# Graph attention over a sparse adjacency: loads, searches, roots and the last group's work put in another order

## The chip, the cores and the metric

One NeuronCore of a Trainium2 chip. The time is that of the device for one execution, in microseconds (us), median of several runs. TensorE (PE) multiplies matrices, VectorE (DVE), ScalarE (ACT) and GpSimd (POOL) work on tiles of 128 partitions, SyncE (SP) issues DMAs. Each engine runs its own list of instructions in order; semaphores hold them together.

## The reference

For 4096 rows x and 4096 neighbour rows of width 256, both float32, and a 0/1 adjacency of 4096 x 4096 int32, in which about one entry in a thousand is 1:

```python
h = maximum(layernorm(x), 0)
neib_att = tanh(neigh @ Wn1 + bn1) @ Wn2 + bn2        # hidden width 32
value    = neigh @ Wv + bv                            # width 128
x_att    = tanh(h @ Wx1 + bx1) @ Wx2 + bx2
ws = leaky_relu(x_att @ neib_att.T, 0.01)
ws = softmax(where(adj > 0, ws, -9e15), axis=1)
out = x + concatenate([h @ Wfx + bfx, ws @ value], axis=1)
```

## The kernel before

**A sparse way.** The kernel doesn't form the 4096 x 4096 scores. It writes a table of the neighbours in HBM (per row 128 values and 32 tanh outputs, 160 floats), reads the whole adjacency (64 MB), finds in each row the columns that are 1, gathers these table rows, and does softmax and sum on them alone. A row has up to 16 found columns ("ranks"): the first J = 3 are its own slots, gathered by `index`. Ranks beyond them ("extra") of all rows of a tile are packed into CH = 2 further gathers of 128 rows: a prefix sum on TensorE gives each row its place, a 0/1 matrix `pick` carries column numbers and q to the packed places (`pick_extra`), and scores and weights travel back and forth with `pickT` and `pick` (`spread_scores`, `give_back`, `mix`). A count of ones per row is checked at the end; if one didn't fit, all engines branch into a dense version (`with ... If(incomplete != 0)`), which doesn't run on this data.

**Tiles and groups.** 32 tiles t of 128 rows, R = 4 to a group g, G = 8 groups. 

**Start.** SP and ACT load weights and `neighT` into `staged`. For j in 0..7 TensorE makes the wide product (`wide_n`), DVE adds the bias (`table_rows`), ACT takes tanh and stores part j of the table (`tanh_rows`, line 767 and 769), GpSimd sums the values (`add_values`). The eight parts stand in buffers that the main work uses later: parts 3 to 5 in the third bit buffer, so `read_adj(2)` waits for their stores to land. SP issues x and the adjacency (`load_x`, `load_adj`) in a fixed order of its queue; a tile has NA = 3 buffers and is loaded when the one three before is read.

**Search.** `read_adj(t)` (ACT, line 753) turns a tile of int32 into bf16 bits and counts them. `search(t)` (PE, lines 581 and 583) adds for each of 512 columns a column code and eight 512-wide bf16 products with scaled unit matrices into PSUM, two buffers. `cells(t)` (DVE, 906) takes the 8 largest of each quarter. `rank` and `decode` (DVE, 919 to 963) make from a whole group's candidates `index`, the extra counts and the masks. `PARTS` says that groups 0 and 1 are ranked in two halves.

**Row side.** `moments(g)` (DVE) makes mean and variance, GpSimd the root (`rstds(g)`: an addition and a power on 4 columns, lines 443 and 445), DVE `shifts(g)`, ACT `normalise(g)` the rows h. TensorE transposes them (`turn_x`), makes left half and hidden (`wide_x`), ACT tanh (`tanh_hid`), TensorE transposes it (`turn_tx`), ACT copies it (`copy_txT`), TensorE makes q (`make_q`), DVE keeps it (`keep_q`).

**Gathers.** GpSimd issues for each group 12 own gathers (line 451) and 8 extra gathers (458); in the last group the extra ones stand between own rows 1 and 2. `rstds(g + 2)` stands inside group g's gathers, before own row 2. The first gather waits for all parts of the table and its mean row.

**The loop.** PE, DVE and ACT run by hand-written lists for i = -1..7: with f = i + 2, group f is searched and ranked, group i + 1 gets its places and its pick, group i its scores, softmax and sums. On PE one turn is `place_extra(i+1)`, `turn_x(f)`, `pick_extra(i+1)`, `spread_scores(i)`, `search(4f+2)`, `wide_x(f)`, `give_back(i)`, `search(4f+3)`, `mix(i)`, `turn_tx(f)`, `make_q(f)`, `search(4(f+1))`, `search(4(f+1)+1)`. On DVE: `keep_q(i+1)`, `extra_places(i+1)`, `cells(4f)`, `own_scores(i)` (lines 1013 to 1045), `extra_index(i+1)`, `softmax_in(i)`, `cells(4f+1)`, `softmax_out(i)`, `extra_rows(i+1)`, `own_sum(i)` (12 instructions, 1075), `shifts(i+3)`, `left_half(f)`, `cells(4f+2)`, `weigh_extra(i)` (1081 to 1086), `moments(i+4)`, `cells(4f+3)`, `result(i)` (1093), `rank(f)` and `decode(f)`. So the index of group i + 2 comes at the end of turn i, one gather group ahead.

**End.** After the loop PE sums the count errors (line 687), DVE makes `flag`, and each engine reads it and branches. SP waits for the output stores before it reads the flag.

Of the kernel before, what the change touches and what calls it, by code (L numbers as in the profile page):

```python
# [5 lines left out]
def preln_gnn(nc, x, adj, neighT, wide, hidden, out):  # L6
# [6 lines left out]
    P = 128  # L13
# [38 lines left out]
    PARTS = [[(0, R // 2), (R // 2, R)]] * 2 + [[(0, R)]] * (G - 2)  # L52
    PARTS_BY = [sum(len(PARTS[i]) for i in range(g + 1)) for g in range(G)]

    ctx = ExitStack()
    with ctx:
# [26 lines left out]
        halfneg = sb("halfneg", [P, R])  # L83
# [270 lines left out]

        def exists(g):
            return 0 <= g < G
# [5 lines left out]
        def _(sp):  # L362
# [18 lines left out]
            load_adj(1)  # L381
            load_x(1)
            load_adj(2)
            load_x(2)
            load_adj(3)
            for t in range(NA + 1, NT):
                load_adj(t)
                if t % R == 1 and t // R + 2 < G:
                    load_x(t // R + 2)
                if t >= 17 and t % R == 1:  # L390
                    store((t - 17) // R)
            for g in range(R, G):
                store(g)
            sp.wait_ge(out_stored, 16 * G)

            sp.wait_ge(flag_ready, 1)
            incomplete = sp.value_load(flag[0:1, 0:1], min_val=0, max_val=1)
            with sp.If(incomplete != 0):
# [17 lines left out]
                dense_loads(G - 1, True)  # L416

        @block.gpsimd
        def _(pool):
# [21 lines left out]
            def rstds(g):  # L441
                pool.wait_ge(var_ready, R * (g + 1))
                nc.gpsimd.tensor_scalar(vareps[:, tiles(g)], meanvar[:, tiles(g), 1], EPS, None, ALU.add).then_inc(vareps_ready, 1)
                pool.wait_ge(vareps_ready, g + 1)
                nc.gpsimd.tensor_tensor(rstd[:, tiles(g)], vareps[:, tiles(g)], halfneg[:], ALU.pow).then_inc(rstd_ready, 1)

            def gather(g):
# [16 lines left out]
                for i, (r0, r1) in enumerate(PARTS[g]):  # L464
                    pool.wait_ge(index_ready, PARTS_BY[g] - len(PARTS[g]) + i + 1)
                    for r in range(r0, r1):
                        if r == 2 and g + 2 < G:
                            rstds(g + 2)
                        if r == 2 and g == G - 1:
                            others()  # L470
                        own(r)
# [27 lines left out]
            for j in range(G):  # L499
                add_values(j)  # L500
                if j == 5:
                    rstds(0)
            pool.wait_ge(vmean_copied, 1)
            nc.gpsimd.dma_start(table[M:M + 1, :], vmean[:]).then_inc(mean_stored, 16)
            rstds(1)
# [10 lines left out]
        def _(pe):  # L516
# [118 lines left out]

            pe.wait_ge(n_weights_loaded, 16 * NNW)
# [21 lines left out]
            search(R + 1)  # L658

            for i in range(-1, G):  # L660
# [3 lines left out]
                if exists(f):  # L664
                    turn_x(f)
                if exists(i + 1):
                    pick_extra(i + 1)
                if exists(i):
                    spread_scores(i)
                if exists(f):  # L670
                    search(R * f + 2)
                    wide_x(f)
                if exists(i):
                    give_back(i)
                if exists(f):
# [6 lines left out]
                if exists(f + 1):  # L682
                    search(R * (f + 1))
                    search(R * (f + 1) + 1)

            pe.wait_ge(check_step, 6)
            nc.tensor.matmul(psCheck, onesf[:], badsum[:], start=True, stop=True).then_inc(check_sum, 1)
# [50 lines left out]
        def _(act):  # L738
# [71 lines left out]
            tanh_hid(0)  # L810
            copy_txT(0)
            normalise(1)
            read_adj(R)
# [50 lines left out]
        def _(dve):  # L864
# [18 lines left out]
            def shifts(g):  # L883
                dve.wait_ge(rstd_ready, g + 1)
# [132 lines left out]
            def own_scores(g):  # L1017
# [18 lines left out]
                if g == G - 1:  # L1036
                    own_products(g)
# [28 lines left out]
            def own_sum(g):  # L1066
# [3 lines left out]
                for j in range(J):  # L1070
# [82 lines left out]
            shifts(1)  # L1153

            for i in range(-1, G):
                f = i + 2
                if exists(i + 1):
                    keep_q(i + 1)
                    extra_places(i + 1)
                if exists(f):  # L1160
# [13 lines left out]
                if exists(i):  # L1174
                    own_sum(i)
# [10 lines left out]
                if exists(i + 4):  # L1186
                    moments(i + 4)
# [13 lines left out]
            dve.wait_ge(check_sum, 1)  # L1201
            nc.vector.tensor_scalar(flag[:], psCheck[0:1, :], 0.0, None, ALU.is_gt).then_inc(flag_ready, 1)

# [77 lines left out]
```

## Time and profile before

| | us |
|---|---|
| median of 3 runs | 328.07 (326.17 to 330.56) |
| profiled execution | 326.77 |
| its span | 325.0 |
| PE busy | 233.5 (72%) |
| DVE busy | 218.8 (67%) |
| POOL busy | 200.5 (62%) |
| ACT busy | 149.2 (46%) |

The span runs from the first to the last instruction of the profiled execution; the time of an execution has 1.8 us more around it. In a row of a timeline stand start, duration, engine, line, operation, output<-inputs and, in brackets, how long the engine had stood idle before it and what released it. PEq, SPq and so on are the sequencers of the engines: branches, loads of a register, issued DMAs. PEclk 1.00 means 2.4 GHz and 0.50 means 1.2 GHz.

### The profile page before, as it was taken

How to read it: one execution, taken by the hardware profiler on the slowest of the kernel's cores; microseconds unless marked ns; L12 is line 12 of the kernel's file. 1: busy time of each engine (PE TensorE's matmuls, PEld its weight loads, DVE VectorE, ACT ScalarE, POOL GpSimd, SP SyncE). 2: the span in 40 equal slices, each digit the busy share in tenths (PEclk: the TensorE clock that was granted, in tenths of full speed). 3: DMA queues.
4: the chain of work that ended last, by engine and by line, in shares of the span. 5: the costliest groups of instructions: out<-in, count | busy, mean ns of one | idle time of the engine just before them, and what ended most of it. 6: DMA issues, size and time to landing. Idle time of an engine off the chain costs nothing.

```text
span 325.0 us, 4033 instructions
## 1 busy us (share of the span) xinstructions
PE 233.5 (72%) x1182; PEld 171.2 (53%) x1198; DVE 218.8 (67%) x911; ACT 149.2 (46%) x137; POOL 200.5 (62%) x210
## 2 busy tenths in 40 slices
PE   3996806356986986898679879866986892846262
PEld 3993501114646663775457476636654681845262
DVE  3346341705888798789679987984988788683260
ACT  1138218285965486377527654862696310000000
POOL 6464014560678784887678577878777776877300
PEclk9999565959697699679858966995799587557555
DMA  7999996959999999999999899899887213113101
GB/s 276 408 404 420 429 414 234 422 205 383 359 401 413 389 350 389 377 364 376 364 322 376 330 357 346 317 374 374 290 313 269 62 41 99 48 35 112 35 0 70
DMA packets 17433, 93.81 MB, mean 289 GB/s; under 512 B 4480, under 2 KB 6942, under 8 KB 13312
## 3 DMA queue, kind: packets, MB, share of 16 engines
q1 hardware_dynamic: 7632, 77.84, 61.2%
q0 software_dynamic: 7712, 10.69, 10.8%
q10 hardware_dynamic: 2064, 4.99, 3.9%
q8 instruction: 10, 0.16, 0.2%
q14 instruction: 15, 0.12, 0.1%
HBM read 89.12 MB, written 6.82 MB: 295 GB/s over the span
## 4 chain that ended last, share of the span: by engine, by line
POOL 22%; DMA 21%; PE 19%; DVE 18%; issue 10%; ACT 6%; SPq 1%; POOLq 1%; ACTq 0%; DVEq 0%
POOL colsall L451 12%; POOL colsall L458 9%; DMA colsall<-table,xindex 8%; DMA table<-bitsall 7%; PE psS L583 6%; DMA adjt<-adj 6%; ACT bitsall L753 5%; PE psO L614 4%; PE psO L622 2%; DVE xall L1075 2%; PE psO L632 2%; PE psW L555 2%; DVE cand L906 2%; PE psS L581 1%; DVE cand L928 1%
## 5 line engine op out<-in xcount | busy, mean ns | idle before, releaser
L451 POOL DMA_INDIRECT colsall<-table,index x96 | 103.8, 1081 | 43.9 <-issue 33.3
L753 ACT ACTIVATE bitsall<-adjt 128x4096 bf16<-128x4096 int32 x32 | 115.4, 3605 | 15.9 <-DMA table<-bitsall 13.5
L458 POOL DMA_INDIRECT colsall<-table,xindex x64 | 70.0, 1093 | 29.4 <-issue 19.2
L583 PE MATMUL psS<-bitsall,bitdiag 128*128 128x512 bf16 x240 | 73.0, 457 | 3.0 <-issue 3.0
L583 PEld LDWEIGHTS psS<-bitsall,bitdiag 128*128 128x128 bf16 x256 | 25.9, 112 | 42.4 <-issue 27.3
L906 DVE MAX8 cand<-psS 128x8 f32<-128x128 f32 x128 | 28.2, 283 | 19.0 <-PE psS L583 18.6
L799 ACT ACTIVATE prob<-leak 128x64 f32<-128x64 f32 x8 | 2.0, 256 | 74.3 <-DVE leak L1054 74.3
L581 PE MATMUL psS<-colcode,ones 1*128 1x512 f16 x32 | 14.9, 466 | 26.8 <-ACT bitsall L753 26.8
L604 PE MATMUL psE<-pk,pick 128*128 128x47 f32 x128 | 21.0, 342 | 16.4 <-DVE pick L979 16.4
L604 PEld LDWEIGHTS psE<-pk,pick 128*128 128x128 f32 x128 | 19.8, 243 | 18.1 <-DVE pick L979 18.1
L1075 DVE SCALAR_TENSOR_TENSOR xall<-colsall,pnorm,xall 128x128 f32<-128x128 f32 x96 | 25.9, 347 | 0.0
L622 PE MATMUL psO<-pnorm,pick 128*128 128x13 f32 x128 | 18.3, 283 | 9.3 <-DVE pnorm L1063 9.3
L555 PEld LDWEIGHTS psW<-wide_all,rowsT 128*128 128x128 f32 x128 | 23.4, 235 | 2.4 <-issue 1.7
L555 PE MATMUL psW<-wide_all,rowsT 128*128 128x160 f32 x128 | 24.5, 346 | 0.0
L622 PEld LDWEIGHTS psO<-pnorm,pick 128*128 128x128 f32 x128 | 18.3, 226 | 9.5 <-DVE pnorm L1063 9.5
L781 ACT ACTIVATE hgrp<-xall,shift,rstd 128x256 f32<-128x256 f32 x32 | 16.6, 588 | 14.2 <-DVE shift L886 13.7
L581 PEld LDWEIGHTS psS<-colcode,ones 1*128 1x128 f16 x32 | 3.0, 93 | 33.7 <-ACT bitsall L753 31.3
L763 ACT ACTIVATE rowsT<-psT 128x1024 f32<-128x1024 f32 x8 | 8.2, 1021 | 23.8 <-PE psT L528 23.8
L614 PE MATMUL psO<-spread,pickT 128*128 128x13 f32 x64 | 14.3, 369 | 6.0 <-DVE spread L1034 6.0
L614 PEld LDWEIGHTS psO<-spread,pickT 128*128 128x128 f32 x64 | 14.0, 331 | 6.4 <-DVE spread L1034 6.4
L614 PE MATMUL psO<-spread,taball 128*128 128x13 f32 x64 | 14.3, 368 | 4.0 <-DVE spread L1034 4.0
L614 PEld LDWEIGHTS psO<-spread,taball 128*128 128x128 f32 x64 | 13.9, 330 | 4.5 <-DVE spread L1034 4.5
(146 smaller groups left out, 355.0 us busy)
## 6 DMA issues: line engine op xcount, KB each, us to landing
adjt<-adj SPq DMA_DIRECT2D x32, 2048.0 KB, 10.4
xall<-x SPq DMA_DIRECT2D x8, 512.0 KB, 11.8
out<-xall SPq DMA_DIRECT2D x8, 512.0 KB
colsall<-neighT ACTq DMA_DIRECT2D x4, 512.0 KB, 7.9
colsall<-neighT SPq DMA_DIRECT2D x4, 512.0 KB, 9.5
colsall<-table,index POOLq DMA_INDIRECT x96
colsall<-table,xindex POOLq DMA_INDIRECT x64
table<-bitsall ACTq DMA_DIRECT2D x3, 320.0 KB, 21.9
```

The source lines that it names most:

```text
L451: nc.gpsimd.indirect_dma_start(cols[b][:, r, j, :], None, table[:, :], bass.IndirectOffsetOnAxis(ap=index[g % 2][:, r, j:j + 1], axis=0), ...
L458: nc.gpsimd.indirect_dma_start(cols[b][:, e // CH, J + e % CH, :], None, table[:, :], bass.IndirectOffsetOnAxis(ap=xindex[:, e:e + 1], axi ...
L555: last = nc.tensor.matmul(psW[:, o:o + TW], rowsT[g % 2][:, k, r * P:(r + 1) * P], wide_w["x"][:, k, :], start=False, stop=r % 2 == 1 and ...
L581: nc.tensor.matmul(psS[b][:], ones16[:], colcode[:], start=True, stop=False)
L583: last = nc.tensor.matmul(psS[b][:], bitdiag[:, k, :], bits[c][:, k * CELL:(k + 1) * CELL], start=False, stop=k == NK - 1)
L604: last = nc.tensor.matmul(psPick[:, e, :], pick[g % 2][:, r, c * P:(c + 1) * P], pk[:, R * g + r, 0:PKW], start=True, stop=True)
L614: last = nc.tensor.matmul(psSpread[:, e // CH, :], pickT[g % 2][:, e, :], spread[:, e, :], start=e % CH == 0, stop=e % CH == CH - 1)
L622: last = nc.tensor.matmul(psBack[:, e, :], pick[g % 2][:, r, c * P:(c + 1) * P], pnorm[:, r, J:RANKS], start=True, stop=True)
L753: nc.scalar.activation(bits[t % NB], adjt[t % NA][:], ACT.Relu, accum_out=adjsum[:, t:t + 1]).then_inc(adj_read, 1)
L781: nc.scalar.activation(hgrp[:, r, :], xall[:, t, :], ACT.Relu, scale=rstd[:, t:t + 1], bias=shift[:, t:t + 1]).then_inc(h_ready, 1)
L906: nc.vector.max(cand[:, r, 8 * s:8 * s + 8], psS[t % 2][:, s * w:(s + 1) * w]).then_inc(cells_kept, 1)
L1075: nc.vector.scalar_tensor_tensor(xr, cols[b][:, r, j, 0:DO], pnorm[:, r, j:j + 1], xr, ALU.mult, ALU.add).then_inc(own_added, 1)
```

## The change

1. SP: `load_adj(2)` and all that follows in its queue waits until part 5 of the table is stored; x parts 1 and 2 come behind tile 2 and tile 3, the later ones one group sooner. SP's wait for the output stores moves behind the flag's branch.
2. PE: `search(4f+1)` moves from the end of a turn to the place between `turn_x(f)` and `pick_extra(i+1)`. ACT: `read_adj(4)` moves ahead of `copy_txT(0)`.
3. GpSimd: roots are made for groups 0, (1, 2), (3, 4), (5, 6), 7, those after the first inside the gathers of groups 0, 1, 3 and 5. On DVE `shifts(1)` moves behind `extra_places(0)`, and moments come one group sooner: (3) and (4) in turn -1, then (i+5).
4. Last group: `own_sum` does j = 0, 1 where it stood and j = 2 behind `weigh_extra`. PE makes the count check and 10 matmuls whose result isn't read behind `spread_scores(7)`, 8 more when the own products are done, 6 behind `give_back(7)`. DVE makes the flag before the own products.

```diff
+    ROOTS = [(0, 1), (1, 3), (3, 5), (5, 7), (7, 8)]
+    ROOTS_BY = [next(n for n, (g0, g1) in enumerate(ROOTS) if g0 <= g < g1) + 1 for g in range(G)]
...
-        halfneg = sb("halfneg", [P, R])
+        halfneg = sb("halfneg", [P, 2 * R])
...
             load_adj(0)
             load_adj(1)
+            sp.wait_ge(table_stored[5], 16)
+            load_adj(2)
             load_x(1)
-            load_adj(2)
+            load_adj(3)
             load_x(2)
-            load_adj(3)
             for t in range(NA + 1, NT):
                 load_adj(t)
-                if t % R == 1 and t // R + 2 < G:
-                    load_x(t // R + 2)
+                if t in (R, R + 1):
+                    load_x(t - 1)
+                if t % R == 1 and t >= 2 * R and t // R + 3 < G:
+                    load_x(t // R + 3)
...
-            sp.wait_ge(out_stored, 16 * G)
-
             sp.wait_ge(flag_ready, 1)
...
+            sp.wait_ge(out_stored, 16 * G)
...
+            def roots(n):
+                g0, g1 = ROOTS[n]
+                ts = groups(g0, g1)
+                pool.wait_ge(var_ready, R * g1)
+                nc.gpsimd.tensor_scalar(vareps[:, ts], meanvar[:, ts, 1], EPS, None, ALU.add).then_inc(vareps_ready, 1)
+                pool.wait_ge(vareps_ready, n + 1)
+                nc.gpsimd.tensor_tensor(rstd[:, ts], vareps[:, ts], halfneg[:, 0:R * (g1 - g0)], ALU.pow).then_inc(rstd_ready, 1)
...
-                        if r == 2 and g + 2 < G:
-                            rstds(g + 2)
+                        if r == 2 and g in (0, 1, 3, 5):
+                            roots((0, 1, 3, 5).index(g) + 1)
...
                 if j == 5:
-                    rstds(0)
+                    roots(0)
             pool.wait_ge(vmean_copied, 1)
             nc.gpsimd.dma_start(table[M:M + 1, :], vmean[:]).then_inc(mean_stored, 16)
-            rstds(1)
...
+            def check():
+                pe.wait_ge(check_step, 6)
+                nc.tensor.matmul(psCheck, onesf[:], badsum[:], start=True, stop=True).then_inc(check_sum, 1)
+
+            def keep_warm(n):
+
+                pe.wait_ge(cells_kept, SEG * NT)
+                for k in range(n):
+                    nc.tensor.matmul(psS[0][:], bitdiag[:, k % NK, :], bits[(NT - 1) % NB][:, 0:CELL], start=True, stop=True)
...
             search(R)
-            search(R + 1)
...
                     turn_x(f)
+                    search(R * f + 1)
                 if exists(i + 1):
                     pick_extra(i + 1)
                 if exists(i):
                     spread_scores(i)
+                if i == G - 1:
+                    check()
+                    keep_warm(10)
+                    pe.wait_ge(prod_ready, G)
+                    keep_warm(8)
...
                     give_back(i)
+                if i == G - 1:
+                    keep_warm(6)
...
                     search(R * (f + 1))
-                    search(R * (f + 1) + 1)
...
             tanh_hid(0)
+            read_adj(R)
             copy_txT(0)
             normalise(1)
-            read_adj(R)
             read_adj(R + 1)
...
                 if g == G - 1:
+                    dve.wait_ge(check_sum, 1)
+                    nc.vector.tensor_scalar(flag[:], psCheck[0:1, :], 0.0, None, ALU.is_gt).then_inc(flag_ready, 1)
                     own_products(g)
                     sum_own()
...
-            shifts(1)
...
                     extra_places(i + 1)
+                if i == -1:
+                    shifts(1)
...
-                    own_sum(i)
+                    own_sum(i, range(J if i < G - 1 else J - 1))
...
                     weigh_extra(i)
-                if exists(i + 4):
-                    moments(i + 4)
+                if i == G - 1:
+                    own_sum(i, [J - 1])
+                if i == -1:
+                    moments(3)
+                if exists(i + 5):
+                    moments(i + 5)
```

## Rows read from the trace of the kernel before

**Rows 1.** The page: its first line, and ScalarE's group of the adjacency reads

```profile
span 325.0 us, 4033 instructions
...
L753 ACT ACTIVATE bitsall<-adjt 128x4096 bf16<-128x4096 int32 x32 | 115.4, 3605 | 15.9 <-DMA table<-bitsall 13.5
```

**Rows 2.** Busy time by stretch, first own gather of groups 1, 5, 7 to the next

```profile
core 0: us, PE busy (x) PEld busy (x) DVE busy (x) ACT busy (x) POOL busy (x), PEclk, DMA share, GB/s
93.02:125.64 32.62, 27.38 (x142) 18.67 (x144) 28.58 (x130) 20.28 (x18) 23.41 (x22) 0.84 0.99 389
...
215.81:246.00 30.19, 23.34 (x129) 16.57 (x130) 23.43 (x97) 18.19 (x16) 23.37 (x22) 0.83 0.92 332
...
275.38:304.40 29.02, 17.50 (x80) 17.00 (x80) 15.68 (x50) 0.26 (x1) 23.23 (x20) 0.56 0.22 62
```

**Rows 3.** Waits: engine, line, releaser: us in total, times, longest

```profile
PE psE L604 <- DVE pick L979: 16.4, 8, 2.9
...
ACT bitsall L753 <- DMA table<-bitsall: 13.5, 1, 13.5
...
POOL colsall L451 <- DVE index L962: 10.6, 5, 3.4
```

**Rows 4.** Timeline of the start: reads 2 and 5, search 5, pick, extra gather

```profile
47.86 3.62 ACT L753 ACTIVATE bitsall<-adjt 128x4096 bf16<-128x4096 int32 x1 [13.45 <-DMA table<-bitsall]
...
68.61 3.60 ACT L753 ACTIVATE bitsall<-adjt 128x4096 bf16<-128x4096 int32 x1
...
73.36 2.18 PE L583 MATMUL psS<-bitsall,bitdiag 128*128 128x512 bf16 x8
...
78.38 1.98 PE L604 MATMUL psE<-pk,pick 128*128 128x47 f32 x16 [1.91 <-DVE pick L979]
...
82.38 1.00 POOL L458 DMA_INDIRECT colsall<-table,xindex  x1 [10.20 <-DVE xindex L998]
```

**Rows 5.** Busy time by stretch, the first 30 us (columns as in rows 2)

```profile
0.00:30.00 30.00, 22.95 (x149) 21.00 (x150) 12.88 (x39) 9.53 (x16) 16.66 (x35) 1.00 0.95 375
```

**Rows 6.** Timeline of the loop: scores of group 0, moments, searches, place, scores, root

```profile
102.06 0.43 DVE L1022 TENSOR_TENSOR prodx<-colsall,got 128x256 f32<-128x256 f32 x1 [0.61 <-DMA colsall<-table,xindex]
...
206.74 1.40 DVE L878 BATCH_NORM_STATS2 stats<-xall 128x6 f32<-128x256 f32 x4
...
214.24 1.90 PE L583 MATMUL psS<-bitsall,bitdiag 128*128 128x512 bf16 x8
...
216.21 0.17 DVE L969 COPY pk<-psE 128x4 f32<-128x4 f32 x1 [1.14 <-PE psE L594]
...
222.26 0.43 DVE L1022 TENSOR_TENSOR prodx<-colsall,got 128x256 f32<-128x256 f32 x1 [2.04 <-DMA colsall<-table,xindex]
...
224.06 1.04 POOL L445 TENSOR_TENSOR rstd<-vareps,halfneg 128x4 f32<-128x4 f32 x1
...
228.29 3.00 PE L583 MATMUL psS<-bitsall,bitdiag 128*128 128x512 bf16 x7 [0.33 <-issue]
```

**Rows 7.** Timeline: give-back and mix of a middle group, then the end

```profile
202.84 1.85 PE L622 MATMUL psO<-pnorm,pick 128*128 128x13 f32 x16
...
206.88 2.05 PE L632 MATMUL psO<-colsall,taball 128*128 128x128 f32 x16 [0.26 <-DVE colsall L1086]
...
306.01 0.56 DVE L1013 TENSOR_TENSOR wide_all<-colsall,pk 128x384 f32<-128x384 f32 x1 [6.94 <-DMA colsall<-table,index]
...
309.58 3.59 PE L622 MATMUL psO<-pnorm,pick 128*128 128x13 f32 x16 [6.95 <-DVE pnorm L1063]
...
315.09 3.79 PE L632 MATMUL psO<-colsall,taball 128*128 128x128 f32 x16 [1.91 <-DVE colsall L1086]
...
318.91 0.69 DVE L1093 TENSOR_TENSOR xall<-psO,xall 128x512 f32<-128x512 f32 x1 [3.88 <-PE psO L632]
...
319.63 0.33 SPq L377 DMA_DIRECT2D out<-xall  x1
...
L691 PEldq COMPARE_BRANCH  x1: 4119/4119/4119, 320.6 to 320.6; - x1
```

More of the change, by code:

```diff
@@ L353, in tiles, with groups @@
             return slice(R * g, R * (g + 1))
+        def groups(g0, g1):
+            return slice(R * g0, R * g1)
         def exists(g):
@@ L439, in add_values @@
                 nc.gpsimd.tensor_tensor(vsum, vsum, tab[j][:, :, 0:DO], ALU.add).then_inc(vsum_added, 1)
[L441 to L445, printed above, removed]
+            def roots(n):
[5 more added lines that the diff above has]
+                nc.gpsimd.tensor_tensor(rstd[:, ts], vareps[:, ts], halfneg[:, 0:R * (g1 - g0)], ALU.pow).then_inc(rstd_ready, 1)
             def gather(g):
@@ L683, in _ @@
                     search(R * (f + 1))
-                    search(R * (f + 1) + 1)
-            pe.wait_ge(check_step, 6)
-            nc.tensor.matmul(psCheck, onesf[:], badsum[:], start=True, stop=True).then_inc(check_sum, 1)
             pe.wait_ge(flag_ready, 1)
@@ L883, in shifts @@
             def shifts(g):
-                dve.wait_ge(rstd_ready, g + 1)
+                dve.wait_ge(rstd_ready, ROOTS_BY[g])
                 dve.wait_ge(var_ready, R * (g + 1))
@@ L1064, in softmax_out, with own_sum @@
                                         ALU.mult).then_inc(pnorm_ready, 1)
-            def own_sum(g):
+            def own_sum(g, js):
                 b = g % NCB
@@ L1069, in own_sum @@
                 dve.wait_ge(h_ready, R * (g + 1))
-                for j in range(J):
+                for j in js:
                     for r in range(R):
@@ L1200, in _ @@
                     nc.vector.tensor_reduce(badsum[:], bad[:], AX.XY, ALU.add).then_inc(check_step, 2)
-            dve.wait_ge(check_sum, 1)
-            nc.vector.tensor_scalar(flag[:], psCheck[0:1, :], 0.0, None, ALU.is_gt).then_inc(flag_ready, 1)
             dve.wait_ge(flag_ready, 1)
```

## The prediction

> **What bounds the kernel now.** I read the page first, then the stretches from the first own gather of one group to that of the next, the waits, and timelines of the start, of steady groups and of the end. The profiled execution took 326.77 us, its span is 325.0 us [rows 1]; the median of the runs, 328.07, lies 1.3 above it, and I add that at the end.
>
> From 93 us on, the kernel is a relay of GpSimd and VectorE. A group's 20 gathers keep GpSimd 23 us of a stretch of about 30 [rows 2]; with the 0.3 us between two issues that is 26 us, with root and longer issues 28 to 29. GpSimd then waits for the next index table, 10.6 us in five places [rows 3]. VectorE is busy 23 to 28 us of each stretch, and TensorE 23 to 27, DMA 0.92 to 0.99 until 246 us: four resources close together, so a saving on one is worth only what the next leaves. ScalarE isn't one of them; its reads (3.6 us each, [rows 1]) wait for the adjacency nowhere after the first.
>
> Ahead of the relay ScalarE stands 13.5 us [rows 3] for table part 5, issued at 25.9 and landed at 47.8, since its buffer is the third bit buffer. Read 2 starts at 47.86, read 5 at 68.61, search 5 runs to 75.5, then place, pick (78.38) and at 82.38 the extra gathers of group 0, for which GpSimd stood 10.2 us [rows 4]. Everything later hangs on these: 8 gathers, landing, the scores of group 0 at 102.06 [rows 6].
>
> **1. Loads held back.** What is queued up to adjacency tile 1 is 9.4 MB (4.2 of neighbours, 0.5 of weights, 0.5 of x, 4.2 of adjacency), the table parts up to 5 are 2.0 MB. The queues moved 375 GB/s over the first 30 us, 11.25 MB [rows 5], in which 2 MB of x parts and tile 2 were mixed. Without these, 11.4 MB are through at about 30.5 to 31; with landing part 5 is there at 32, not 47.8. Then tile 2 (2.1 MB at 417 GB/s, 5.0 us, with 1 us to start and 0.7 to land) is in at 39, and each later tile with the x part between comes 6.3 us on: tile 3 at 45.3, tile 4 at 52.5 and tile 5 at 59.5, with 1 us each for gathers that now start at 42. Read 2 is 9 us earlier than at 47.86, tile 3 and what follows are held by DMA, not by ScalarE.
>
> The Trainium skill (DMA: Bandwidth & Descriptors, section on the anatomy of one DMA) gives a copy about 2 us of fixed cost, most of it the receipt of the write, longest for HBM, and a table store is such a write. By that rule the wait in SP's queue costs 1 us more than I allow, and the total below would be 318.5 + 1 = 319.5.
>
> How much of it reaches group 0's pick: search 3 ends at about 52.5 and the second half of its index is ready 4.3 us later. ScalarE now reads tile 4 (52.6 to 56.3) before it copies txT(0), so q(0) is made at 57 to 58.4 and search 4 ends at 61.5. Only behind that stand place(0), VectorE's pick masks (2.8 us) and, new, shifts(1) at 64.7, which had been at 62.9. Normalise(1) takes 2.1, so read 5 runs 66.9 to 70.5 and not 68.6 to 72.2: of 9 us, 1.7 are left. But the place and the masks no longer stand behind search 5. It ends at 74.5 (half clock, 3.9 us as those after a pause), and pick follows at once, ahead of 78.38 by 3.9. GpSimd's extra gathers start at 78.5. They need 6.7 + 3.9 us and land with the same 10.3 us after the last issue: 98.1. VectorE carries moments(4) in this stretch too (1.8 us, as 1.40 and its aggregates [rows 6]) and is there at 98.7. Scores of group 0: 102.06 becomes 98.8, **-3.3**. Bounds: +3 (part 5 lands as late as before), -6 (tile 4 comes 2 us earlier, full clock).
>
> **2. Search ahead of the pick, in the loop.** Place waited for search 4f+1, VectorE 1.14 us for place [rows 6]. Now place waits only for the extra counts, and the search of 2.2 us (1.90 and the column code, [rows 6]) fills the 2 us in which TensorE waited for the masks, 16.4 us over 8 groups [rows 3]. Worth 1.1 us where VectorE comes straight from the group before, nothing where it waits for a landing (2.04 us at 222.26 [rows 6]). Bounds 0 to 1.4 a group; at half clock it turns over, see below.
>
> **3. Roots for two groups.** A root is 1.04 us, with its addition 1.3 between two gathers; inside the loop there are 4 instead of 6, so the stretches of groups 2 and 4 are 1.3 shorter. A root on 8 columns isn't in the trace: between 1.04 and 2.1. I take 1.3; 3 such roots cost 0.8, in stretches where GpSimd waits anyway. Moments move one group up: 1.8 us leave iteration 3.
>
> **Sum of the loop.** From scores to the second next group's first gather are 23.6 to 25 us, from a last extra issue to its scores 7.7 to 10.3. Written on from 98.8: group 2's gathers start at 122.4 (before 125.6), group 3's at 151.3 (155.8), group 4's at 182.4 (187.0), group 5's at 209.9 (215.8), group 6's at 240 (246.0), group 7's at 269.9 (275.38, the start of the last stretch in [rows 2]). So **-2.2** on top of -3.3 is what is left of parts 2 and 3 at the end: -5.5. DMA holds: a stretch moved 332 GB/s x 30.19 us = 10.0 MB; in 29 us that is 345, under the 389 that it reached [rows 2].
>
> **4. The last group.** Gathers take the 29.0 us that they took [rows 2]. TensorE ran the last give-back at half clock, 3.6 us (309.58), and the last mix 3.8 (315.09), where a group in the middle took 1.85 and 2.05 (202.84, 206.88) [rows 7]. The unread matmuls: 10 start behind spread_scores and the count check, which end at 303.1 - 5.5 = 297.6, each 0.43 at half clock (3.00 for 7, [rows 6]) and 0.21 to 0.24 at full. Search 4 was at half clock for 4.1 us and search 5 right behind it (2.18 for 8, [rows 4]) nearly all at full, so I let the clock rise within the first 10. They end at 300.5 to 301.9; the own products are through at 301.1, 8 more end at 303 to 303.6, and give-back is due at 304.1. If all 18 are at half clock it starts 1.2 late. Then give-back takes 1.85 and isn't the last: 8 own sums of 0.27 end at +2.2, the three steps of weigh_extra take 1.85, mix 2.05, result 0.7. From pnorm to the end of the result it was 319.6 - 309.5 = 10.1; now 2.2 + 1.85 + 2.05 + 0.7 + 0.2 = 7.0: **-3.1**. The 4 last own sums (1.1) lie under mix. Bounds +1 and -3.3.
>
> **5. The end.** After the result at 319.6 SP stores (319.63), waits, reads the flag; TensorE reads the flag at 319.7 and its branch takes 4.1 us, to 324.7 [rows 7]: that, not the store, ends the span. Now the flag is known before mix, and TensorE starts its branch as mix ends, 0.9 sooner. SP reads the flag under the store. TensorE is still last: **-1.0** (0 to -1.9).
>
> Sum: -5.5 - 3.1 - 1.0 = -9.6. Span 315.4, execution 317.2, and with the 1.3 of the median **318.5 us**.
>
> **Rivals.** *Adjacency loads become the bound* (chance 0.18). For it: share 0.99 at 93 to 125 us [rows 2], five x parts ahead of tile 6, an empty queue from 27 to 33. Against: 0.92 later. ScalarE would wait on tiles 6 to 12 and group 0 to 2 keep their old times; parts 3 to 5 remain at 1 + 4.1: 328.1 - 5.1 = 323.
>
> *The dense matmuls come too late or the clock falls again* (0.13). Parts 1 to 3 and 5 hold, part 4 gives 1.2 away: -5.5 + 1.2 - 1.0 = -5.3, 322.8. For it: the clock rose around the mix of group 6 and was gone for the next.
>
> *Part 5 of the table lands late all the same* (0.05). Then read 5 is 7 us later, pick gives 4 back: +3 for -3.3, sum -3.3: 324.8. It decides at about 36 us, beyond which the start gains nothing.
>
> *The search delays the pick: slower* (0.06). Behind place stand transposes 1.1, search, pick 2.1, and spread_scores wants to start 5.5 us after the index. At full clock that fits (1.1 + 2.2 + 2.1 = 5.4). At half clock search is 3.9 (3.00 for 7 matmuls [rows 6]) and pick 3.6, together 8.6: 3 us late in each of 6 groups, all on the relay: +18.6 - 9.6 + 2.2 = +11.2, 339. For it: the clock falls some 4 us behind this place in most groups. Against: it is full at that place itself, 1.90 for the 8 matmuls just ahead of it [rows 6].
>
> **Numbers.** The forecast has 0.58. Range 312.5 to 325: below, the earlier tile 4 and -1.9 at the end; above, the first three rivals. A change of this kernel is told from none at about 2%, here 321.5 and 334.6. Faster 0.64 (0.55 of the forecast, the rest from the first two rivals), same 0.30, slower 0.06.
>
> **What would show it.** Right: read 2 near 39, read 5 near 67, the first extra gather near 78.5, scores of group 0 near 99, gathers of group 7 near 270, last mix about 2 us, TensorE's branch last. Wrong: ScalarE waits on adjacency after 60 us; the pick starts later behind place than 3.5 us; root over 2 us; last give-back or mix of 3.6 us.

## The result, and the profile after

Median 317.82 us (316.17 to 319.87, 4 runs) against 328.19 for the kernel before on the same chip (4 runs): ratio 0.9685, 95% interval 0.9598 to 0.9771. The prediction was 318.5 us, range 312.5 to 325. The profiled execution took 316.17 us, its span is 314.4, 10.6 under that of before [rows 1]. Here and below medians are of all executions of a kernel, ratios and their intervals of those within 1.5% of its fastest.

The span can be cut at four marks, each one row of a timeline in both traces:

| mark | before | after | gained in this piece |
|---|---|---|---|
| first own gather of group 7 | 275.38 | 270.43 | 5.0 |
| from there to the last own products' start | 30.63 | 29.68 | 0.9 |
| from there to the end of the result | 13.59 | 10.87 | 2.7 |
| from there to the span's end | 5.4 | 3.4 | 2.0 |

First, busy time by stretch, with the columns of [rows 2]: the first 30 us as in [rows 5], then the stretch of group 1, those of groups 2 to 5 one by one, and the last one.

```profile
0.00:30.00 30.00, 23.02 (x146) 21.13 (x147) 12.35 (x37) 8.77 (x14) 16.67 (x35) 1.00 0.94 370
88.50:120.10 31.60, 25.90 (x136) 16.21 (x136) 29.27 (x134) 19.47 (x18) 23.70 (x22) 0.85 0.99 385
120.10:147.80 27.70, 24.25 (x136) 16.42 (x138) 25.54 (x111) 18.18 (x16) 21.59 (x20) 0.88 1.01 390
147.80:181.10 33.30, 23.93 (x130) 16.66 (x131) 24.72 (x105) 18.18 (x16) 22.47 (x22) 0.85 0.87 321
181.10:209.70 28.60, 27.03 (x143) 17.91 (x144) 25.25 (x105) 19.30 (x18) 22.52 (x20) 0.82 0.98 369
209.70:241.80 32.10, 22.80 (x121) 16.42 (x121) 21.81 (x93) 17.07 (x15) 23.93 (x23) 0.78 0.85 304
270.40:299.00 28.60, 18.51 (x83) 17.92 (x85) 13.95 (x44) 0.26 (x1) 22.25 (x20) 0.56 0.23 64
```

Read the second column of figures, the length of a stretch: 31.6, 27.7, 33.3, 28.6, and 32.0 from gather to gather for the fifth. Before, the same five (first gather to first gather) were 32.6, 30.2, 31.2, 28.8 and 30.2. The short stretches became shorter by 2.5 and 0.2, and the long ones behind them longer by 2.1 and 1.8. From group 1 to group 7 it is 181.9 us after and 182.4 before: the loop gained next to nothing, and 4.5 of the 5.0 us were won before it. Group by group the lead at the first own gather was 4.5 us (group 1), 5.5, 8.0, 5.9, 6.1, 4.3 and 5.0 (group 7): it grew to group 3 and went back.

The waits of after, in us in total, times, longest:

```profile
POOL colsall L461 <- DVE index L984: 20.9, 4, 11.4
...
DVE prodx L1044 <- DMA colsall<-table,xindex: 16.6, 6, 6.1
...
ACT bitsall L775 <- DMA adjt<-adj: 12.8, 4, 4.4
...
POOL colsall L468 <- DVE xindex L1020: 10.4, 1, 10.4
...
POOL vareps L453 <- DVE index L984: 6.5, 1, 6.5
```

The 13.5 us for a table part [rows 3] are gone. ScalarE waits 12.8 us for the adjacency, 3.0 at tile 0 (before: 2.4) and 9.8 at tiles 2 to 4, where it had waited nowhere: these 9.8 stand in the place of the 13.5. The 11.4 of GpSimd's 20.9 is its wait before the very first gather, which now starts at 43.1 (before: 52.4). The second row has grown: VectorE waits 16.6 us for landings of extra gathers, where it had waited 5.6. For own gathers it waits 1.5 us now and had waited 6.9, all in the last group.

### The profile page after: what moved, and what is told of

It reads as the page before. It is cut to its first block, busy times and chain, and to the rows that moved or that the text cites. A ratio compares the mean times of both kernels' runs of the same rounds, so it can differ in the third digit from the quotient of the medians.

```text
span 314.4 us, 4077 instructions
## 1 busy us (share of the span) xinstructions
PE 231.6 (74%) x1206; PEld 162.7 (52%) x1222; DVE 219.3 (70%) x911; ACT 149.4 (47%) x137; POOL 199.2 (63%) x204
## 4 chain that ended last, share of the span: by engine, by line
DVE 28%; PE 24%; DMA 21%; POOL 12%; issue 9%; ACT 3%; SPq 1%; POOLq 0%; DVEq 0%; ACTq 0%
DMA adjt<-adj 12%; DMA colsall<-table,xindex 7%; PE psS L592 7%; POOL colsall L461 6%; POOL colsall L468 6%; PE psO L623 5%; DVE cand L928 3%; DVE xall L1099 3%; PE psO L641 2%; ACT bitsall L775 2%; PE psS L653 2%; DMA table<-bitsall 2%; DVE stats L900 2%; DVE cand L950 2%; PE psE L613 2%
## 5 line engine op out<-in xcount | busy, mean ns | idle before, releaser
L775 ACT ACTIVATE bitsall<-adjt 128x4096 bf16<-128x4096 int32 x32 | 115.4, 3606 | 12.8 <-DMA adjt<-adj 12.8
L592 PE MATMUL psS<-bitsall,bitdiag 128*128 128x512 bf16 x241 | 78.1, 477 | 2.2 <-issue 1.4
L803 ACT ACTIVATE hgrp<-xall,shift,rstd 128x256 f32<-128x256 f32 x32 | 16.6, 588 | 19.6 <-DVE shift L908 19.0
L623 PE MATMUL psO<-spread,pickT 128*128 128x13 f32 x64 | 12.7, 343 | 13.2 <-DVE spread L1056 13.2
L564 PEld LDWEIGHTS psW<-wide_all,rowsT 128*128 128x128 f32 x128 | 20.3, 208 | 2.0 <-issue 1.3
L564 PE MATMUL psW<-wide_all,rowsT 128*128 128x160 f32 x128 | 21.3, 315 | 0.0
L613 PEld LDWEIGHTS psE<-pk,pick 128*128 128x128 f32 x128 | 18.2, 218 | 4.7 <-DVE pick L1001 3.0
L613 PE MATMUL psE<-pk,pick 128*128 128x47 f32 x128 | 17.4, 307 | 2.9 <-DVE pick L1001 2.9
L631 PE MATMUL psO<-pnorm,pick 128*128 128x13 f32 x128 | 16.5, 269 | 2.4 <-DVE pnorm L1087 2.4
L537 PE MATMUL psT<-ident,hgrp 128*128 128x128 f32 x64 | 10.3, 314 | 7.4 <-ACT hgrp L803 5.1
L547 PE MATMUL psW<-wide_all,colsall 128*128 128x160 f32 x64 | 11.5, 342 | 5.2 <-DMA colsall<-neighT 5.2
L1044 DVE TENSOR_TENSOR prodx<-colsall,got 128x256 f32<-128x256 f32 x8 | 3.4, 425 | 16.6 <-DMA colsall<-table,xindex 16.6
## 6 DMA issues: line engine op xcount, KB each, us to landing
adjt<-adj SPq DMA_DIRECT2D x32, 2048.0 KB, 10.4
xall<-x SPq DMA_DIRECT2D x8, 512.0 KB, 12.8
```

What stands on the lines that cost most here:

```text
L564: last = nc.tensor.matmul(psW[:, o:o + TW], rowsT[g % 2][:, k, r * P:(r + 1) * P], wide_w["x"][:, k, :], start=False, stop=r % 2 == 1 and ...
L592: last = nc.tensor.matmul(psS[b][:], bitdiag[:, k, :], bits[c][:, k * CELL:(k + 1) * CELL], start=False, stop=k == NK - 1)
L613: last = nc.tensor.matmul(psPick[:, e, :], pick[g % 2][:, r, c * P:(c + 1) * P], pk[:, R * g + r, 0:PKW], start=True, stop=True)
L623: last = nc.tensor.matmul(psSpread[:, e // CH, :], pickT[g % 2][:, e, :], spread[:, e, :], start=e % CH == 0, stop=e % CH == CH - 1)
L631: last = nc.tensor.matmul(psBack[:, e, :], pick[g % 2][:, r, c * P:(c + 1) * P], pnorm[:, r, J:RANKS], start=True, stop=True)
L775: nc.scalar.activation(bits[t % NB], adjt[t % NA][:], ACT.Relu, accum_out=adjsum[:, t:t + 1]).then_inc(adj_read, 1)
```

## The experiments

The theory after reading this trace: (a) the hold moves reads 2 to 4, but read 5 is set by `shifts(1)`, which now waits behind the masks; (b) from the scores of group 0 on, index g + 2, its 20 gathers, their landing and the scores of g + 2 form a ring, so that VectorE's time saved in one turn comes back as a wait for the landing in the next; (c) the end gains by TensorE's clock. Rivals: the hold alone carries the gain; the search ahead of the pick or the double roots carry it; the end gains by the early flag.

How far two traces of the same work differ has to be known first. Seven traces below have the start of the changed kernel (after, `after_again`, u2, u4, u5, u6, i2): their read 5 starts at 66.1 to 67.5 and their scores of group 0 at 97.3 to 99.5. From there to the scores of group 7 the six with its loop and roots (after, `after_again`, u1, u4, u5, u6) take 194.0 to 198.3 us, the two of the early shift 197.2 and 199.4. So a difference under 2 us at the scores of group 0, or under 4 in the loop, between two single traces shows nothing.

### Without the hold, and with the hold alone

`u1_no_hold` is the changed kernel without SP's wait:

```diff
-            sp.wait_ge(table_stored[5], 16)
```

> The changed kernel without SP's wait for table part 5; the rest stays. Theory 'held loads' (most of the start's gain is the early landing of part 5): read 2 is back at 46 to 48 us, the scores of group 0 are 4 to 7 us later than 98.1, and all that follows is, so about 322 to 325 against 317.8. Rival 'relay' (the start's gain is soaked up later by waits of the loop, whose pace is set by landings): group 7's scores within 1.5 us of 293.2 and a time within 1.5 of the changed kernel.

Measured: 318.85 us, ratio 0.9738 (0.9679 to 0.9797), scores of group 0 at 99.44, of group 7 at 293.47 (293.21 in after). So 'held loads' fell and 'relay' fits. `a1_hold_only` is the kernel before with the hold and the order of loads that goes with it, and no other edit:

```diff
             load_adj(1)
+            sp.wait_ge(table_stored[5], 16)
+            load_adj(2)
             load_x(1)
-            load_adj(2)
+            load_adj(3)
             load_x(2)
-            load_adj(3)
```

> The kernel before with the held loads alone (wait for part 5, then tile 2, x 1, tile 3, x 2). Shift 1 stands where it did, right behind the second decode, so the early tiles reach the pick: theory 'shift in the way' (the changed kernel loses most of the hold's gain because shift 1, and with it read 5, stands behind search 4 and the pick masks of group 0) says read 5 at 61 to 64 us, first extra gather at 76 to 79, scores of group 0 at 96 to 98.5 and 322 to 324. Rival 'hold is worth 1' (only what taking the wait out of the changed kernel cost): read 5 not before 67, 326 to 328.

Measured: 322.02 us, ratio 0.9879 (0.98 to 0.9959), scores of group 0 at 97.43, of group 7 at 294.43 (297.9 before). Read 5 stands at 64.11 and the first extra gather at 77.56, about where 'shift in the way' has them.

So the hold put into the kernel before is worth some 4 us. Taken out of the changed kernel it costs 1.0 in the medians and 1.3 at the scores of group 0, both inside what equal kernels differ by. ScalarE's timelines say why. Without the hold, in the changed kernel:

```profile
47.92 3.62 ACT L774 ACTIVATE bitsall<-adjt 128x4096 bf16<-128x4096 int32 x1 [13.25 <-DMA table<-bitsall]
...
55.29 3.60 ACT L774 ACTIVATE bitsall<-adjt 128x4096 bf16<-128x4096 int32 x1
...
67.38 3.60 ACT L774 ACTIVATE bitsall<-adjt 128x4096 bf16<-128x4096 int32 x1
```

With it, in the changed kernel (after), ScalarE's reads 2, 4 and 5 and the first extra gather:

```profile
39.53 3.62 ACT L775 ACTIVATE bitsall<-adjt 128x4096 bf16<-128x4096 int32 x1 [4.36 <-DMA adjt<-adj]
...
52.56 3.62 ACT L775 ACTIVATE bitsall<-adjt 128x4096 bf16<-128x4096 int32 x1 [3.02 <-DMA adjt<-adj]
...
64.16 2.07 ACT L803 ACTIVATE hgrp<-xall,shift,rstd 128x256 f32<-128x256 f32 x4 [7.72 <-DVE shift L908]
66.14 3.60 ACT L775 ACTIVATE bitsall<-adjt 128x4096 bf16<-128x4096 int32 x1
...
77.90 1.00 POOL L468 DMA_INDIRECT colsall<-table,xindex  x1 [10.37 <-DVE xindex L1020]
```

Read 2 differs by 8.4 us, read 4 by 2.7 and read 5 by 1.2; the first extra gather (79.09 and 77.90) and the scores of group 0 (99.44 and 98.14) keep this 1.2 to 1.3, which is no more than equal starts differ by. Read 4 had stood at 65.0 before the change, and is at 55.29 without the hold and 52.56 with it: most of its move is that it went ahead of `copy_txT(0)` and `normalise(1)`. Then ScalarE stands 7.72 us for `shift`. (a) holds so far. At the scores of group 0 the hold alone gives 4.6 us, the other edits without it 2.6, and all together 3.9: the two do the same job and don't add up. For the whole time the hold alone isn't enough (ratio 0.9879 for 0.9685). Which of the other edits gives the 2.6 was not tried one by one.

### The shift before the masks

```diff
             decode(0, 1)
+            shifts(1)
...
-                if i == -1:
-                    shifts(1)
```

> The changed kernel with shifts(1) back right behind the second decode of group 0, ahead of q and the masks; the root for groups 1 and 2 is there at 59.3. 'Shift in the way': normalise(1) starts at 59.5 and not 64.2, read 5 at about 61.5 where its load allows, first extra gather at 73 to 75, scores of group 0 at 94 to 96, 313.5 to 316. Rival 'loads in the way': tile 5 lands at 64 or later, scores of group 0 within 1 us of 98.1 and no gain.

Measured: 316.53 us, ratio 0.9712 (0.9652 to 0.9771), scores of group 0 at 92.89, of group 7 at 290.08: group 0 earlier than expected, the time half a microsecond above the 316 expected. Both kernels once more, on one chip (before: 327.0):

> The changed kernel once more, on the same chip as the next three, to compare them with it directly: 0.967 to 0.975 of the kernel before.

> Shift 1 ahead of q and the masks, once more beside the changed kernel. Theory 'shift in the way': its lead at the scores of group 0 (92.9 against 98.1 us) lasts to the end in part, 1.5 to 4 us faster than the changed kernel. Rival 'soaked up': the loop's landings give it all back, within 1 us.

Measured: `after_again` 315.86 us (313.32 to 321.13), ratio 0.9612 (0.9568 to 0.9656); `i1_again` 314.42 (310.33 to 315.7), ratio 0.9567 (0.9511 to 0.9624). The changed kernel did better here than the 0.967 to 0.975 expected. The trace of `after_again` is of its longest execution, 321.13 us, with the scores of group 0 at 99.53 and of group 7 at 297.79: the 5.0 us by which after leads at group 7 aren't there in every execution. The start of `i1_again`, ScalarE and then TensorE and GpSimd:

```profile
60.27 2.07 ACT L803 ACTIVATE hgrp<-xall,shift,rstd 128x256 f32<-128x256 f32 x4 [3.77 <-DVE shift L908]
62.25 3.60 ACT L775 ACTIVATE bitsall<-adjt 128x4096 bf16<-128x4096 int32 x1
...
67.22 3.62 ACT L775 ACTIVATE bitsall<-adjt 128x4096 bf16<-128x4096 int32 x1 [0.37 <-DMA adjt<-adj]
...
72.85 3.62 ACT L775 ACTIVATE bitsall<-adjt 128x4096 bf16<-128x4096 int32 x1 [1.91 <-DMA adjt<-adj]
```

```profile
66.53 3.24 PE L592 MATMUL psS<-bitsall,bitdiag 128*128 128x512 bf16 x8
69.61 1.88 PE L613 MATMUL psE<-pk,pick 128*128 128x47 f32 x16
...
73.51 0.99 POOL L468 DMA_INDIRECT colsall<-table,xindex  x1 [5.49 <-DVE xindex L1020]
```

Read 5, search 5, pick and the first extra gather are all some 4 us earlier than after (66.14, 70.42, 73.81 and 77.90), and the scores of group 0 are 5.5 us earlier than in after (92.61 for 98.14), 4.4 or more earlier than in any trace with the changed kernel's start: the shift was in the way, and that is shown. Of the lead 1.2 to 3.1 us are left at group 7 and 1.4 in the medians; the intervals of the ratios overlap: that this kernel is faster than the changed one is likely and not shown. Where the lead goes can be seen: reads 6 and 7 (67.22, 72.85) now wait for the adjacency, and VectorE's waits for extra landings are the longest of all kernels here. One turn on the lead is already gone:

```profile
113.95 0.99 POOL L468 DMA_INDIRECT colsall<-table,xindex  x1 [0.30 <-issue]
...
126.18 0.42 DVE L1044 TENSOR_TENSOR prodx<-colsall,got 128x256 f32<-128x256 f32 x1 [7.78 <-DMA colsall<-table,xindex]
```

The last extra gather of group 1 is issued 3.1 us earlier than in after (117.02) and lands 12.2 us behind its issue, with a DMA share of 1.01 from 114 to 126 us, so the scores of group 1 come 2.2 us later than in after (123.98). `i1_shift_early` has them at 126.34. The waits in all:

```profile
DVE prodx L1044 <- DMA colsall<-table,xindex: 20.2, 6, 7.8
...
ACT bitsall L775 <- DMA adjt<-adj: 14.7, 7, 4.4
```

### The search put back, and single roots

`u2_search_back` makes search 4f + 1 at the turn's end for f of 2 and more:

```diff
                     turn_x(f)
-                    search(R * f + 1)
+                    if i == -1:
+                        search(R * f + 1)
...
                     search(R * (f + 1))
+                    search(R * (f + 1) + 1)
```

> The changed kernel with search 4f+1 back at the end of the turn, for f of 2 and more (search 5 stays where the change put it). Theory 'landing relay' (in every second turn VectorE waits 6 us for the extra gathers, so work saved on VectorE ahead of the scores is mostly slack): VectorE waits about 1.1 us for place again, the landings' waits shrink by as much, and the time grows by 0 to 2 us. Rival 'search pays': 1.1 us in each of 7 turns, 7 us or more.

Measured: 319.18 us, ratio 0.976 (0.9681 to 0.9839). `u7_one_root_search_back` makes roots for one group at a time besides:

```diff
-    ROOTS = [(0, 1), (1, 3), (3, 5), (5, 7), (7, 8)]
+    ROOTS = [(g, g + 1) for g in range(G)]
...
-                        if r == 2 and g in (0, 1, 3, 5):
-                            roots((0, 1, 3, 5).index(g) + 1)
+                        if r == 2 and g + 2 < G:
+                            roots(g + 2)
...
             nc.gpsimd.dma_start(table[M:M + 1, :], vmean[:]).then_inc(mean_stored, 16)
+            roots(1)
```

> As the run before, and a root per group again: one at the start for group 1, six in the loop. Theory 'landing relay': the path from group g's first own gather to its last extra landing, the scores, and group g+2's first gather closes every second group, so a root of 1.3 us in groups 2 and 4 counts in full: 2 to 3 us later than the run before. Rival 'hidden': GpSimd waits 2 to 6 us before groups 4 and 6 anyway, so the roots cost nothing.

Measured: 319.12 us, ratio 0.9711 (0.9656 to 0.9765). Scores of group 0 to scores of group 7: 195.1 us after, 195.4 in u2, 198.3 in u7. The search's place in the loop changes nothing that these runs can tell, and 'search pays' fell. The waits of u2 show what it had seemed to win:

```profile
POOL colsall L461 <- DVE index L986: 19.7, 5, 11.6
...
DVE prodx L1046 <- DMA colsall<-table,xindex: 5.5, 3, 3.7
```

With the search at the turn's end VectorE waits 5.5 us for extra landings and not 16.6, while TensorE's wait for `pick` is back at 14.0, and group 7's scores (294.71 for 293.21) are no further behind than the start (99.36 for 98.14) and the scatter make them: the time of VectorE that the move freed had become waiting. That fits (b). The double roots show in no time (medians 319.12 and 319.18), and the 2.9 us in the loop between u7 and u2 are less than `after_again` differs from after; the kernel before, with single roots, took 195.8. What they are worth stays open. Their price was measured, the root on 4 columns and on 8 in after:

```profile
L455 POOL TENSOR_TENSOR rstd<-vareps,halfneg 128x8 f32<-128x8 f32 x3 | 5.3, 1769 | 0.3
L455 POOL TENSOR_TENSOR rstd<-vareps,halfneg 128x4 f32<-128x4 f32 x2 | 2.1, 1044 | 0.2
```

### Extra gathers first

If the ring of (b) is closed by the landing of the extra gathers, these should go ahead of the own rows 2 and 3 in all later groups, as in the last group:

```diff
-                        if r == 2 and g == G - 1:
+                        if r == 2 and (g == G - 1 or g >= 2):
                             others()
...
-                if g < G - 1:
+                if g < 2:
                     others()
```

(VectorE's products and sums of the own rows go behind the extra scores in the same groups.)

> The changed kernel with, for groups 2 to 6 too, the extra gathers ahead of own rows 2 and 3, and on VectorE the extra products and spread ahead of the own products, as the last group has it. Theory 'landing relay' (first gather of a group, its 20 issues, the last landing, scores to the index two groups on, first gather again: this round trip takes 59 to 60 us for two groups and sets the pace): the last landing is then followed by the own products and sums, 1.3 us, and no longer by extra products and TensorE's spread, 5.2 us, so each round trip is 2 to 4 us shorter, 4 to 10 in all, and group 7's scores come at 283 to 289. Rival 'VectorE and DMA': they carry the pace, GpSimd only waits elsewhere (for xindex, 1 to 3 us a group), and the time is within 2 us of the changed kernel or above it.

> Both: shift 1 early and the extra gathers first. Landing relay: the gain of the run before and 1 to 4 us of shift 1. Rival: as the run before.

Measured: `i2_extra_first` 317.37 us, ratio 0.9725 (0.9686 to 0.9764); `i3_both`, with the early shift besides, 314.79, ratio 0.9558 (0.9506 to 0.961). Against their own bases (315.86 and 314.42 on the same chip) neither gains, and the scores of group 7, expected at 283 to 289, stand at 293.48 in i2. By the ratios i2 is even about 1% slower than `after_again` (0.9612), whose interval ends at 0.9656; the first measurement of the changed kernel, 0.9685, lies between. GpSimd in i2, from the end of one group to the extra gathers of the next, and the waits:

```profile
154.29 1.00 POOL L461 DMA_INDIRECT colsall<-table,index  x1 [0.30 <-issue]
...
155.67 1.68 POOL L455 TENSOR_TENSOR rstd<-vareps,halfneg 128x8 f32<-128x8 f32 x1
161.03 1.13 POOL L468 DMA_INDIRECT colsall<-table,xindex  x1 [3.69 <-DVE xindex L1020]
```

```profile
DVE wide_all L1035 <- DMA colsall<-table,index: 20.3, 6, 6.5
POOL colsall L468 <- DVE xindex L1020: 19.5, 6, 10.3
...
POOL colsall L461 <- DVE index L984: 15.0, 6, 11.7
...
DVE prodx L1044 <- DMA colsall<-table,xindex: 3.9, 3, 2.6
```

VectorE's wait for extra gathers fell from 16.6 to 3.9 us, and its wait for own gathers, which now land last, rose from 1.5 to 20.3: it waits 24.2 us for landings in all, where it had waited 18.1. GpSimd's wait for `xindex` rose from 10.4 to 19.5, since the pick isn't ready that early. So (b) is right that landings meet VectorE in most turns, and its forecast that a shorter way behind the last landing shortens the round trip fell. What sets the pace of the loop stays open. A wait that the profile shows largest was again worth nothing by itself.

### The end: unread matmuls, split sum, early flag

```diff
                     check()
-                    keep_warm(10)
-                    pe.wait_ge(prod_ready, G)
-                    keep_warm(8)
...
-                if i == G - 1:
-                    keep_warm(6)
```

> The changed kernel without the 24 unread matmuls and the wait for the own products ahead of 8 of them. Theory 'clock': the last give-back takes 3.6 us again and the last mix 3.8, at 1.2 GHz, and the end is 3 to 3.5 us later. Rival 'split': the gain of the last group comes from the split own sum and the time is within 1 us.

Measured: 321.84 us, ratio 0.9781 (0.9715 to 0.9847). TensorE's last group without them, in `u4_no_warm`:

```profile
305.95 3.59 PE L631 MATMUL psO<-pnorm,pick 128*128 128x13 f32 x16 [5.79 <-DVE pnorm L1082]
311.45 3.78 PE L641 MATMUL psO<-colsall,taball 128*128 128x128 f32 x16 [1.92 <-DVE colsall L1105]
```

and with them, in after:

```profile
298.69 5.91 PE L653 MATMUL psS<-bitsall,bitdiag 128*128 128x512 bf16 x17 [0.24 <-issue]
304.43 1.85 PE L631 MATMUL psO<-pnorm,pick 128*128 128x13 f32 x16
306.14 1.45 PE L653 MATMUL psS<-bitsall,bitdiag 128*128 128x512 bf16 x6
308.20 2.05 PE L641 MATMUL psO<-colsall,taball 128*128 128x128 f32 x16 [0.61 <-DVE colsall L1110]
```

Give-back is 1.74 us shorter and mix 1.73: the granted clock in them is 1.00 (2.4 GHz) with the unread matmuls and 0.50 (1.2 GHz) without. From the scores of group 7 to the result's end it is 17.8 us with them and 21.1 without, 3.3 apart. From the own products' start, where no gather is waited for any more, it is 10.87 and 13.58, 2.7 apart, and 10.3 to 11.5 in the ten other traces that have them. The ratios are 1% apart, some 3 us, with intervals that overlap. The clock is the cause of this 2.7, and this is shown by the traces.

`u5_whole_sum` has the own sum in one piece again:

```diff
-                    own_sum(i, range(J if i < G - 1 else J - 1))
+                    own_sum(i, range(J))
...
-                if i == G - 1:
-                    own_sum(i, [J - 1])
```

> The changed kernel with the last own sum in one piece. 12 instructions of 0.27 us end 3.3 us behind pnorm, the fast give-back 2.6 behind it, so weigh_extra starts about 0.8 us later and so does all behind it. Theory: +0.5 to +1.1 us from the own products to the end of the result. Rival (split without effect): under 0.2.

Measured: 317.57 us, ratio 0.9703 (0.9619 to 0.9786), which can't be told from after. From the own products to the result's end it is 11.37 us for 10.87, at the lower end of what was expected, and from the start of give-back to the start of mix 4.41 and not 3.77, since mix waits for `weigh_extra` behind 12 sums:

```profile
306.43 3.24 DVE L1099 SCALAR_TENSOR_TENSOR xall<-colsall,pnorm,xall 128x128 f32<-128x128 f32 x12
...
310.18 1.23 DVE L1110 TENSOR_TENSOR colsall<-colsall,xprob 128x1024 f32<-128x1024 f32 x1
```

`u6_flag_late` puts count check and flag behind the loop and SP's wait ahead of its branch:

```diff
-                    check()
                     keep_warm(10)
...
+            check()
             pe.wait_ge(flag_ready, 1)
...
-                    dve.wait_ge(check_sum, 1)
-                    nc.vector.tensor_scalar(flag[:], psCheck[0:1, :], 0.0, None, ALU.is_gt).then_inc(flag_ready, 1)
...
+            sp.wait_ge(out_stored, 16 * G)
             sp.wait_ge(flag_ready, 1)
...
-            sp.wait_ge(out_stored, 16 * G)
```

> The changed kernel with count check, flag and branches behind the last result and SP's wait for the stores ahead of the flag, as before. Theory: TensorE's branch (3.4 to 4.1 us) starts after the flag and ends the span 5.0 to 5.5 us behind the result instead of 3.4, so +1.6 to +2.1. Rival (the branch takes its time only where its target was not yet fetched, and is fast when late): within 0.5.

Measured: 318.61 us, ratio 0.9764 (0.9707 to 0.982). Time alone doesn't tell; the trace does, and it is as the theory has it. TensorE's branch in u6 (from its engine queue: durations in ns, then the start),

```profile
L713 PEldq COMPARE_BRANCH  x1: 4062/4062/4062, 313.7 to 313.7; - x1
```

and in after, with its mix from 308.20 to 310.25:

```profile
L713 PEldq COMPARE_BRANCH  x1: 3362/3362/3362, 309.2 to 309.2; - x1
```

In u6 the result ends at 312.7 and the branch at 317.8, the span at 318.1: 5.4 us behind the result, as before. In after it is 3.4: 2.0 from the early flag and SP's later wait together; which of the two, was not tried. The rival fell: the late branch took 4.06 us.

## Why the prediction was right

The time was right (318.5 for 317.82, span 315.4 for 314.4). The sum comes out right with two terms of the wrong size, the loop's and the end's, of opposite sign, and with a gain of the start put down to one edit where two share it. That the total is within 1 us is in part luck: the traces of equal kernels differ by more.

**Part 1, the start: right to within 1 us, by its own steps.** Predicted and measured: read 2 39 and 39.5, read 3 45.3 and 45.7, read 4 52.5 to 52.6 and 52.56, read 5 66.9 and 66.1, first extra gather 78.5 and 77.9, scores of group 0 98.8 and 98.1, so -3.9 for -3.3. SP's queue was released at 32.2 where I had 32, 5.7 us after the part's issue: by the Trainium skill (DMA: Bandwidth & Descriptors, section on the anatomy of one DMA) it would be 33, and no such microsecond shows on top; that section is on copies issued by GpSimd, and this store went out by ScalarE's queue. What failed is the heading: I called this term the loads held back. Held alone they gave 4.6 us at the scores of group 0 in the kernel before and 1.3, no more than the scatter, in the changed one. The other edits without the hold gave 2.6, and there pick stood ready behind search 5 (`u1_no_hold`: search 5 at 71.66, pick at 75.05): by the timeline it is the step that read 4 goes ahead and that place and masks "no longer stand behind search 5". The step that read 5 keeps only "of 9 us, 1.7", because the shift stands behind the masks, was right, and undoing that alone gave 5.3 and 5.5 us at this point.

**Parts 2 and 3, the loop: over-sized.** Predicted: "-2.2 on top of -3.3", at the gathers of group 7. Measured there: -5.0, of which -3.9 stood at the scores of group 0, so -1.0; from the gathers of group 1 on it is -0.5. My forecasts for single groups were within 3.6 us (151.3 for 147.8, 182.4 for 181.1, 209.9 for 209.7, 240 for 241.8, 269.9 for 270.4), yet I let turns gain independently and kept 7.7 to 10.3 us for a landing, where 10.5 and more were seen. This is the step that failed. VectorE in after, at the turn behind the shortest stretch, waits:

```profile
146.52 1.00 POOL L468 DMA_INDIRECT colsall<-table,xindex  x1 [0.30 <-issue]
...
157.05 0.42 DVE L1044 TENSOR_TENSOR prodx<-colsall,got 128x256 f32<-128x256 f32 x1 [6.07 <-DMA colsall<-table,xindex]
```

The last extra gather landed 10.5 us after its issue with the DMA share at 1.00, where it had been 8.7 before at 0.98 in the same group. The 2.5 us that the stretch of group 2 had won went back in that of group 3. Part 2 alone was within its bounds, at the lower one: 0 to 1.4 a group, measured nothing that can be told. An 8-column root is 1.68 to 1.95 us in after and not 1.3: bounds right, value low.

**Part 4, the last group: right mechanism, 0.4 too much.** Pnorm to the result's end: 7.35 us for 7.0, -2.7 for -3.1. "I let the clock rise within the first 10" was early: the seen 17 of the 18 matmuls took 5.91 us and end at 304.6, so give-back, whose pnorm was ready at 303.6, started 0.8 late. That is two thirds of the way to the 1.2 that I gave them for running all at half clock. The granted clock was 0.50 from 298.5 to 301 us, 0.73 in the mean to 304.5, and 1.00 from there. Gathers: 29.0 predicted to stay, 0.9 shorter; GpSimd is busy 22.25 us in it for 23.23 [rows 2], since its longest issues were 2.48, 1.56 and 1.54 us before and 1.97, 1.53 and 1.43 after. Why an issue is long at times is open.

**Part 5, the end: -1.0 predicted, -2.0 measured, just beyond its bound of -1.9.** The failed steps: "TensorE starts its branch as mix ends", and "TensorE is still last". The branch began at 309.2, a microsecond after mix's first matmul began and one before its last ended; it took 3.36 and not 4.12 us, and ended at 312.6, 1.8 before the span.

Sum of terms, predicted and measured: start and loop -5.5 and -5.0; last gathers 0 and -0.9; last group -3.1 and -2.7; end -1.0 and -2.0; together -9.6 and -10.6. The misses are of both signs and cancel to 1 us.

**Rivals.** Adjacency as the bound: ScalarE waits on no tile after 4 in after, only with the early shift does it (0.37 us at 67.22 and 1.91 at 72.85): fallen for this change. Matmuls too late: it happened by 0.8 of the 1.2 us, without the clock falling again. Part 5 late: fallen. The search delays the pick: fallen as a loss of 11 us, but my own sign of it came up. TensorE's waits for `pick` are 2.9 us in all in after, where they were 16.4 [rows 3]: the search fills that time, as part 2 had it. But in groups 1, 2 and 6 the search ran at half clock for a part or all of it (3.19 us for 7 matmuls at 94.90), and the pick starts 5.0 to 5.2 us behind place, beyond my 3.5, where it was 3.0 to 3.1 before. VectorE waits for the pick 0.2, 1.4 and 1.0 us in these three groups, so the search gives back up to 2.6 us there: what that cost in time, no run shows apart.

## What to carry to other kernels

Where two engines pass work round through a transfer, time saved in one turn is only worth what the landing in the next leaves; mark the same event in every turn of both traces and look whether the gain lasts two turns. Take the trace of the same kernel twice before you read a difference of 3 us. Test each part of a change alone and also left out: here the loads' hold is worth 4 us alone and next to nothing inside, since other edits do the same job. And unread matmuls ahead of a short, late chain on TensorE pay (2.7 us here), if they start early enough to be through when the real work comes.

## What the runs showed of the hardware

The root (a power) on 128x8 took 1.77 us in the mean in after (1.67 to 2.29 in all traces) and on 128x4 1.04: 1.7 times for twice the columns. TensorE's branch at the end took 4.06 to 4.12 us where it came behind everything (before, a1, u6) and 3.31 to 3.88 where the flag was early; in after it began under running matmuls. The three table parts in the bit buffer, of 320 KB each, landed in 22 us (median) with adjacency tiles 2 and 3 queued beside them, and in 12 with these held back, part 5 in 5.7. The last extra gather of a group took 8.7 to 12.2 us to land in four stretches with a DMA share of 0.98 to 1.02 (groups 0 and 2 before, 2 in after, 1 in `i1_again`). The largest landing wait of VectorE moved from the extra gathers (16.6 us) to the own ones (20.3, `i2_extra_first`) without a gain in time.
